# Where the filter net's bias rows are added: all behind the second normalisation of layer 0

## What was changed

Two calls of `add_bias` are taken out: the one within the loop of the value sum (columns 0 to 5) and the one behind each tile of the second normalisation (6 to 20). Columns 0 to 5 now come behind the last tile, ahead of the ten additions that prepare the residual, and 6 to 55 behind these. The work is the same, and so are columns 56 to 79.

```diff
-                if c >= CH0 - 6 * 8 and c % 8 == 4:
-                    n = (c - CH0 + 6 * 8) // 8
-                    add_bias(range(n, n + 1))
...
                 dve.tensor_scalar(hn[:, t, :], h0[:, t, :], mv[:, t, 0:1], rstd[:, t:t + 1],
                                   ALU.subtract, ALU.mult).then_inc(S("hn3"), 1)
-                add_bias(range(6 + 3 * t, 9 + 3 * t))
-
+
+            add_bias(range(len(stage_kept)))
             for t in range(NT):
                 link(dve.tensor_tensor(out=h0[:, t, :], in0=h0[:, t, :], in1=brow[:, D:2 * D], op=ALU.add))
                 dve.tensor_tensor(out=X[:, t, :], in0=h0[:, t, :], in1=X[:, t, :], op=ALU.add).then_inc(S("h0_read"), 1)
 
-            add_bias(range(21, EC - 24))
+            add_bias(range(len(stage_kept), EC - 24))
```

## The computation

```python
h = jnp.maximum(_layernorm(x), 0.0)
x = x + _L0_gnn_ref(h, ...)        # graph attention, then a feed-forward net
h = jnp.maximum(_layernorm(x), 0.0)
x = x + _L1_gnn_ref(h, ...)

# in layer 0, N = 625 nodes, D = 512
agg = segment_sum(v[src] * sa[:, :, None], dst)      # the value sum
h1 = node_feature + agg @ Wo + bo
h2 = layer_norm(h1, ln2_g, ln2_b)                    # the second normalisation
h2 = gelu(h2 @ W1 + b1) @ W2 + b2
return h1 + h2

# in layer 1, E = 10000 edges, C = F = 128
h = shifted_softplus(f_ij @ Wf1 + bf1)
W = (h @ Wf2 + bf2) * rcut_ij[:, None]               # the filter net
...
agg = segment_sum(x_ij, idx_i)                       # x_ij uses a row of W for each edge
```

## Where the time went without the edit

| | us |
|---|---|
| median of three runs | 807.63 |
| lowest and highest | 806.89, 808.75 |
| profiled execution, its own time | 805.82 |
| its span in the profile | 804.0 |

### Its profile

One profiled execution on the slowest core, in us unless ns is written; L12 is line 12 of the kernel. 1 busy time (PEld: TensorE's weight loads), 2 busy tenths in 40 slices (PEclk: granted clock), 3 DMA queues, 4 the chain that ended last, 5 costly groups with the idle time before them and its releaser, 6 DMA issues.

```text
span 804.0 us, 9996 instructions
## 1 busy us (share of the span) xinstructions
PE 691.8 (86%) x2802; PEld 398.6 (50%) x2807; DVE 551.1 (69%) x1501; ACT 329.3 (41%) x793; POOL 450.7 (56%) x482
## 2 busy tenths in 40 slices
PE   2779968798999799999869999999487788788996
PEld 2247534365556355555437774445233343344875
DVE  6745373389999588897697413441388999997654
ACT  2661564376777500000331111000177888785021
POOL 5777772777777567777657734340345666561000
PEclk9999999999999989999979999999789999999999
DMA  8630296565558989866998994527399988851001
GB/s 259 234 110 5 85 379 221 156 170 143 174 156 245 389 272 323 270 182 183 328 325 267 379 332 130 199 107 263 108 384 307 296 286 287 161 154 44 1 1 65
DMA packets 87304, 168.44 MB, mean 210 GB/s; under 512 B 26028, under 2 KB 29542, under 8 KB 86000
## 3 DMA queue, kind: packets, MB, share of 16 engines
q1 hardware_dynamic: 57504, 96.69, 36.2%
q0 software_dynamic: 26096, 69.23, 27.2%
q10 hardware_dynamic: 3650, 1.87, 0.9%
HBM read 106.68 MB, written 61.07 MB: 209 GB/s over the span
## 4 chain that ended last, share of the span: by engine, by line
PE 53%; DVE 19%; DMA 11%; issue 7%; POOL 5%; ACT 5%; SPq 0%; ACTq 0%; POOLq 0%; DVEq 0%
PE PS L1610 11%; PE PS L1648 9%; PE PS L1670 9%; DMA ARENA<-x_table,BIG 6%; POOL ARENA L684 5%; PE PS L1489 4%; PE PS L1713 4%; DVE MAXIMA L1193 4%; PE PS L1454 3%; PE PS L1512 2%; DMA s_table<-ARENA 2%; DMA w_table<-BIG 2%; PE PS L1612 1%; DVE ARENA L1173 1%; PE PS L1700 1%
## 5 line engine op out<-in xcount | busy, mean ns | idle before, releaser
L1700 PE MATMUL PS<-ARENA,O 128*128 128x512 f32 x168 | 96.7, 658 | 35.6 <-ACT ARENA L897 35.5
L650 POOL DMA_INDIRECT logit<-s_table,gidx x88 | 84.1, 956 | 31.2 <-issue 26.5
L1610 PE MATMUL PS<-ARENA,O 128*128 128x512 f32 x176 | 98.1, 650 | 1.7 <-DVE ARENA L1267 1.5
L638 POOL DMA_INDIRECT slots_dram<-BIG,pos x80 | 78.4, 980 | 30.2 <-issue 24.1
L1454 PE MATMUL PS<-wf,WO 128*128 128x512 f32 x160 | 83.6, 625 | 11.7 <-DVE WO L1025 3.8
L684 POOL DMA_INDIRECT ARENA<-x_table,BIG x49 | 53.7, 1096 | 34.8 <-issue 22.8
L1648 PE MATMUL PS<-BIG 128*128 128x320 f32 x256 | 71.7, 444 | 1.6 <-ACT BIG L840 1.6
L1670 PE MATMUL PS<-BIG,ARENA 128*128 128x512 f32 x160 | 70.3, 593 | 0.9 <-ACT ARENA L849 0.9
L660 POOL DMA_INDIRECT ARENA<-v_table,gidx x48 | 49.8, 1037 | 24.5 <-DVE ARENA L1267 12.6
L1648 PEld LDWEIGHTS PS<-BIG 128*128 128x128 f32 x256 | 50.0, 196 | 23.2 <-ACT BIG L840 2.0
L1193 DVE TENSOR_REDUCE MAXIMA<-PS 128x8 f32<-128x1024 f32 x44 | 52.6, 1219 | 10.1 <-PE PS L1538 10.1
(11 more groups left out here) (349 smaller groups left out, 1534.5 us busy)
## 6 DMA issues: line engine op xcount, KB each, us to landing
BIG<-slots_dram SPq DMA_DIRECT2D x49, 259.0 KB, 4.5
w_table<-BIG SPq DMA_DIRECT2D x36, 256.0 KB, 2.8
w_table<-WP SPq DMA_DIRECT2D x35, 256.0 KB, 2.7
BIG<-in_L_gnn_W_dram SPq DMA_DIRECT2D x16, 256.0 KB
ARENA<-w_table SPq DMA_DIRECT2D x16, 256.0 KB, 5.0
s_table<-ARENA SPq DMA_DIRECT2D x3, 1280.0 KB, 8.9
WP<-w_table SPq DMA_DIRECT2D x15, 256.0 KB, 5.5
s_table<-ARENA SPq DMA_DIRECT2D x3, 1220.0 KB, 6.6
```

The lines of the kernel that those rows point to most:

```text
L638: pool.indirect_dma_start(out=slots_dram[0][:, :], out_offset=bass.IndirectOffsetOnAxis(ap=pos_all[:, 0, c:c + 1], axis=0), in_=packs[0][: ...
L650: pool.indirect_dma_start(out=logit[:, c, :], out_offset=None, in_=s_table[:, :], in_offset=bass.IndirectOffsetOnAxis(ap=gidx[:, 2, c:c + ...
L1610: pe.matmul(PS[:, ds(tile, 1), :].rearrange("p a n -> p (a n)"), O[:, m, :], msgs[:, m, :], start=False, stop=False)
L1700: pe.matmul(scatter_bank(tile), O[:, c % 4, :], M[:, c % 3, 0:4, :].rearrange("p m f -> p (m f)"), start=False, stop=False)
```

## On the chip

The edit saved 0.52% of the run time.

Over 20 runs of each, the changed kernel takes 805.18 us in the median (803.53 to 810.14) and the kernel before 810.14 us (806.89 to 815.01). The ratio is 0.9948, with a 95% interval of 0.9931 to 0.9965, which is a gain of 2.8 to 5.6 us, 4.2 us at the ratio itself; the two medians differ by 5.0 us.

The account below looks back on a forecast made before the run. The prediction took VectorE's bias columns between normalised tiles as the bound, with ScalarE's order next: the gaps fall from 20.3 to 14.2 us, and this gain of 6.1 us gives 801.6 us, with a range of 798.3 to 804.6.

Parts of the forecast that it names:

- the bias columns were on the chain: Between normalised tiles, value sum to W1 product: three columns make about 2.2 us of VectorE's 5.07 us from tile to tile.
- those in the value sum were worth nothing: In the value sum, TensorE is busy 51.89 of 52 us, so taking six columns out gives nothing.
- I expect ScalarE to become the link: Between normalised tiles: ScalarE's fixed order sets gaps of 3.85 us twice and 3.25 twice, 14.2 instead of 20.3 us.
- the late scatters just fit: In the W1 product: column 27 lands near 454 us, and its GELU stalls TensorE only from about 455.
- The strongest way to a slower time: Scatters and ring reloads at 2.0 us a column: TensorE loses 10 us, time about 811; slower by over 0.2%: 0.04.
- a better clock: On TensorE: denser work may keep the higher clock; at the lower clock transposes take some 0.6 us longer.
- the base: Whole time of the kernel before, 807.63 us, from which the forecast took its gain of 6.1 us.

## Review

### Why the prediction was right in direction and wrong in size

**The main cause.** The gain comes from the bias columns that VectorE added between the tiles of the second normalisation, three behind each tile. With them VectorE needed 5.07 us from one tile to the next, and TensorE idled 6.29 us for normalised tiles; without them TensorE idles 2.56 us, and the stretch from the value sum to the W1 product falls from 35.3 to 30.8 us. Moving only the columns of the tiles, and not those of the value sum, gave the same (30.4 us, and 805.16 us of time against 805.18 with the whole change).

**Right: the bias columns were on the chain, and those in the value sum were worth nothing.** The prediction read this from TensorE being busy for 51.89 of 52 us in the second half of the value sum. The value sum took 98.5 us before and 99.1 after, and putting its six columns back cost nothing that the times show.

**Wrong: the next limit.** The step "I expect ScalarE to become the link" failed. The prediction let ScalarE's evacuations and square roots set the gap from one normalised tile to the next, 3.85 us twice and 3.25 us twice, 14.2 us in all, for a gain of 6.1 us. It had no term for TensorE's output projections, 3.44 us a tile, which make 4.31 us with two sets of transposes of 0.44 us and 3.87 us with one. That floor lies above ScalarE's: the four gaps fell from 20.0 to 15.9 us, and the stretch gave 4.5 us in place of 6.1. The floor was tested by leaving out half of each output projection. In the changed kernel the gaps then fell to 3.70, 3.71, 3.21 and 3.22 us, 13.8 in all, and the stretch to 26.7 us; in the kernel before, the gaps stayed at VectorE's pace, 4.87 us for the first and 5.05 to 5.06 for the others, and the stretch lost only the 1.7 us of the first projection. So ScalarE's sum was near right, as the second floor and not the first. The prediction had weighed VectorE and ScalarE but never summed the third engine over the same stretch, though TensorE's busy time from 394 to 417 us was 15.19 us of 23. Idle time that one engine's delay causes looks like slack, and most of it went when the delay did.

The Trainium skill, FP8 and Floating Point Precision, section TensorE Precision Notes, says that true FP32 takes four passes through the PE array. An estimate from that page, 4 steps of 512 columns in four passes at 2.4 GHz, is 3.41 us for a projection; the trace has 3.44 us at a granted clock of 1.00, so it agrees.

**Right in outcome, in part by luck: the late scatters just fit.** The bias columns and with them the scatters start later with the change, and ScalarE needs column 27's scatter for its ninth GELU. The prediction had it landed near 454 us and TensorE stalling from about 455, which is 43 and 44 us behind a W1 product that starts at 411. The W1 product began at 415.9 us; the scatter landed 44.7 us behind that, at 460.6, and TensorE ran out of work 45.5 us behind it and idled 0.2 us. The pace was 1.38 us a column (425.32 to 454.32 for 21), better than the 1.46 of the prediction, but the landing took 6.3 us and not 3. TensorE had this room because its clock was at half when the W1 product began, which the prediction did not count on: the ten blocks of the product that need no ninth GELU took 45.5 us, where ten at the later pace of 4.31 us make 43.1. By this estimate TensorE would have stalled for over 2 us without the low clock. The strongest way to a slower time, 2.0 us a column, didn't happen.

**Not gained in the traces: a better clock.** The prediction left open that a denser TensorE keeps the higher clock. The granted clock stood at 0.50 (1.2 GHz) from about 412 to 422 us before and from about 414 to 420 after; it fell during or just behind TensorE's longest idle times of the stretch (4.40 us before, 2.56 us after). The W1 product came out alike, 72.6 and 72.7 us. Over whole executions the mean granted clock was 0.970 in the 20 runs of the changed kernel and 0.968 in 31 runs of the kernel before, and within those 31 the time was 0.7 us shorter for each 0.001 of clock. By this estimate about 1 us of the gain may go with the clock; no run separates it, and the kernel before with halved projections was as fast as the changed kernel (804.62 us) at 0.967.

**Wrong: the base.** 801.6 us was 807.63 less 6.1. Three runs within 1.9 us gave 807.63, and twenty gave 810.14, with 8.1 us between lowest and highest. 2.5 of the 3.6 us by which the forecast missed the time of 805.18 us are in the base, and the other 1.1 in the gain (6.1 us forecast, 5.0 between the medians); the range, below 804.6, was too narrow by taking three runs for the spread.

### What to carry to other kernels

When work is taken off an engine that sets a stage's pace, sum every other engine's work for one step of that stage, TensorE's included; the largest of these sums caps the gain. Here VectorE's 5.07 us fell by three columns of 0.73 us to about 2.9, but TensorE's 3.87 to 4.31 us was the new pace. With two of the three columns left in place the stretch was 31.5 us against 30.4 with none, so they could have stayed for about 1 us. And when deferred work feeds a ring that something else waits for, work out when its last item lands, not when it is issued.

### What the runs showed of the hardware

A scatter took longer to land while the DMA engines were crowded. In the changed kernel the six scatters of padding rows around the end of the value sum landed 3.0 us after issue in the median (DMA share 0.48 from 380 to 388 us), the sixteen from the ring's ARENA buffers in the W1 product (0.95 from 416 to 488 us) 5.4 us, and column 27 took 6.29. In the kernel before, the six scatters issued from 385.8 to 392.1 us, ahead of its W1 product, took 6.5 to 7.2 us in the median by buffer, with a share of 0.86 from 382 to 394 us. The move left the stretch from 394 to 412 us nearly without transfers, 0.10 against 0.97 before, and filled the W1 product, 0.95 against 0.84 in the 72 us from its start. It cost TensorE 0.2 us. The windows of after (us; PE, PEld, DVE, ACT, POOL busy; granted clock; DMA share; GB/s; PEld is TensorE's load of weights):

```profile
394.00:412.00 18.00, 16.75 (x60) 8.66 (x58) 10.68 (x23) 9.42 (x24) 0.00 (x0) 1.00 0.10 38
416.00:488.00 72.00, 71.51 (x256) 49.65 (x256) 46.73 (x115) 13.21 (x17) 54.83 (x51) 0.97 0.95 345
```

TensorE's clock fell to half around the start of the W1 product in the profiles of both kernels and of all four variants, but not for the same time. With only the tiles' columns moved it was back by 416 us, and the stretch from W1 to W2 product took 71.4 us; in the others it took 71.6 to 73.3 us. In the kernel before with halved projections it also fell between 406 and 410 us (0.60 and 0.55), where TensorE had idled 2.26 and 2.24 us shortly before.

ScalarE's change of tables ahead of the first square root is on its timeline with 1.28 us. It starts 0.01 us behind the evacuation in front of it, and the square root starts 0.01 us behind it. The Trainium skill, ScalarE: Activation LUTs, section What ACT_TABLE_LOAD costs, gives about 1283 ns for the load, with which the trace agrees, and a drain of about 1380 ns beside it, of which nothing is seen on either side of the load here; the measurement decides:

```profile
395.04 1.28 ACT L828 ACT_TABLE_LOAD   x1
396.33 0.29 ACT L828 ACTIVATE std<-mv,eps 128x1 f32<-128x1 f32 x1
```
